# A tuned six-layer attention kernel: another order of the pieces inside a half, with the first split, the last output product and the first input moved

## The diff under test

It gives other slots to the pieces of PE, ACT and DVE inside a step. In PE's step the second slot comes after the weighted sum and the third after the scores; in ACT's step the squares go ahead of the mask, the inverse norms follow the mask directly, and the copy of the weighted sum (gather) goes ahead of the second values copy; in DVE's step two pieces of the softmax part change places with pieces of the feed-forward part. The lag of the inverse norms itself stays 2. The rest:

- The output product of the last half, eight matmuls after the last step, is laid in pieces into the five steps that only drain the pipeline; one matmul stays behind.
- The high part of the gated block's first input is written by ACT, and half 0 of that input is prepared ahead of the last weighing of the top 2 block; the split of the second gated weight set is done earlier.
- The first splits of the layer weights (v and qk0) leave the place ahead of the gated loop and stand in its last two groups, their low parts on DVE and no longer on POOL (GpSimd).
- Between the gated block and the layers, ACT writes the high part of the unshifted input and loads its function table before it copies the output; DVE clears pbd earlier.

```diff
-WEIGHTED_AT = 2
-PE_AT = dict(out=((3, 3), (4, 1), (4, 3), (4, 3)), centre=(5, 0), var=(5, 3), gates=((6, 2), (6, 3), (6, 3)), ups=((6, 3), (7, 0), (7, 3)), down=(7, 3))
-ACT_AT = dict(square=(5, 4), scale=(6, 2), gates=(7, 0), high=(7, 5), v=(12, 5), qk0=(13, 5), qk1=(2, 5))
-DVE_AT = dict(attended=(5, 0), apply=(5, 4), ups=((6, 4), (7, 2), (7, 2)), out=(7, 4))
+WEIGHTED_AT = 1
+PE_AT = dict(out=((4, 0), (4, 0), (4, 2), (4, 3)), centre=(5, 0), var=(5, 2), gates=((6, 1), (6, 2), (6, 2)), ups=((6, 2), (7, 0), (7, 2)), down=(7, 3))
+ACT_AT = dict(square=(5, 4), scale=(6, 1), gates=(7, 0), high=(7, 5), v=(12, 5), qk0=(13, 5), qk1=(2, 5))
+DVE_AT = dict(attended=(5, 1), apply=(5, 4), ups=((7, 0), (7, 2), (7, 2)), out=(7, 4))
...
+            def last_output(l, k, slot):
+                if slot == 0:
+                    first = min(2 * (k - STEPS), k - STEPS + 2)
+                    if first == 0:
+                        pe.wait_ge(S["f_v2"], l * NH + 1)
+                    attention_out(l, NH - 1, first, min(2 * (k - STEPS) + 2, k - STEPS + 3))
...
                 if k >= STEPS:
-                    return
+                    return last_output(l, k, slot)
...
                     between(l, k, 0)
-                    between(l, k, 1)
                     if live(l, k, "weighted"):
...
-                    between(l, k, 2)
+                    between(l, k, 1)
                     if live(l, k, "scores"):
                         scores(*of(l, k, "scores"))
+                    between(l, k, 2)
                     between(l, k, 3)
...
-            attention_out(l, 1, 0, HP)
+            attention_out(l, 1, HP - 1, HP)
...
+            for j in range(NH):
+                act.wait_ge(R1["add"], (E - 1) * NH + j + 1)
+                activate(half(x_high, j), half(x_res, j), ACT.Copy).then_inc(S["c2_xh"], 1)
...
+            nc.scalar.preload_act_table_set("natural_log_exp_and_others")
             for j in range(NH):
                 act.wait_ge(S["c2_out"], j + 1)
                 activate(half(v, j), bank(6 + j), ACT.Copy).then_inc(S["c2_v"], 1)
+                act.wait_ge(S["c2_out"], NH)
+                act.wait_ge(S["c2_v"], j + 1)
+                activate(half(xs_high, j)[0:DH, :], half(v, j)[0:DH, :], ACT.Copy).then_inc(S["a_xh"], 1)
...
+                    if k < STEPS:
+                        squares(l, k)
                     if live(l, k, "mask"):
                         mask(*of(l, k, "mask"))
-                    if k < STEPS:
-                        squares(l, k)
+                    if live(l, k, "inverse"):
+                        inverse_norms(*of(l, k, "inverse"))
                     if k < STEPS and k % HP < TH:
                         values(l, k // HP, 2 * (k % HP))
-                    if live(l, k, "inverse"):
-                        inverse_norms(*of(l, k, "inverse"))
...
+            def first_split(n):
+                dve.wait_ge(S["in_w" + n], 16)
+                a, b = l2_parts["w" + n]
+                nc.vector.tensor_copy(w_high[:, a:b], l2w[:, a:b]).then_inc(S["split_h"], 1)
+                dve.wait_ge(S["split_h"], list(SPLITS).index(n) + 1)
+                tt(w_low[:, a:b], l2w[:, a:b], w_high[:, a:b], ALU.subtract).then_inc(S["split_" + n], 1)
...
-            gated_in(0)
+            top2(r1)
+            gated_first(1)
             gated_in(1)
-            gated_split(1)
-            for n, at in SPLITS.items():
-                if at >= SPLIT_AT:
-                    dve.wait_ge(S["in_w" + n], 16)
-                    a, b = l2_parts["w" + n]
-                    nc.vector.tensor_copy(w_high[:, a:b], l2w[:, a:b]).then_inc(S["split_h"], 1)
             for g in range(GU):
                 e, j = divmod(g, NH)
+                if g in (GU - 2, GU - 1):
+                    first_split(("v", "qk0")[g - GU + 2])
...
-                if isinstance(l, int) and l == 0:
-                    nc.vector.tensor_copy(high[0:DH, :], half(v, j)[0:DH, :]).then_inc(S["a_xh"], 1)
...
+                    feed_forward(l, k, 0)
                     if live(l, k, "turned"):
                         turned(*of(l, k, "turned"))
+                    feed_forward(l, k, 1)
                     if live(l, k, "sums"):
                         sums(*of(l, k, "sums"))
-                    feed_forward(l, k, 0)
-                    feed_forward(l, k, 1)
                     if k < STEPS:
                         turn(l, k)
                     feed_forward(l, k, 2)
-                    feed_forward(l, k, 3)
                     if live(l, k, "front"):
                         front(*of(l, k, "front"))
+                    feed_forward(l, k, 3)
                     feed_forward(l, k, 4)
...
-            link(nc.vector.memset(pbd, 0.0))
-            dve.wait_ge(S["c2_v"], 1)
+            dve.wait_ge(S["c2_out"], NH)
...
-            for n, at in SPLITS.items():
-                if at >= SPLIT_AT:
-                    split_weights(0, n)
```

More of the change, by code:

```diff
@@ L1001, in steps @@
                     feed_forward(l, k, 4)
+                    if live(l, k, "gather"):
+                        gather(*of(l, k, "gather"))
                     if k < STEPS and k % HP < TH:
                         values(l, k // HP, 2 * (k % HP) + 1)
-                    if live(l, k, "gather"):
-                        gather(*of(l, k, "gather"))
                     feed_forward(l, k, 5)
-            nc.scalar.preload_act_table_set("natural_log_exp_and_others")
             steps(0, 0, SPLIT_AT)
@@ L1235, in top2, with gated_half, gated_first @@
                     weigh(g - 2)
-                    if r is r1 and g == E:
-                        gated_split(0)
+                    if r is r1 and g in (E, E + 3):
+                        gated_split((g - E) // 3)
+                    if r is r1 and g == E + 5:
+                        link(nc.vector.memset(pbd, 0.0))
                 weigh(NH * E - 2)
+                if r is r1:
+                    gated_first(0)
                 weigh(NH * E - 1)
-            top2(r1)
+            def gated_half(e, j):
+                gate = gate_c[:, e * ROWS + j * HR:e * ROWS + (j + 1) * HR]
+                tt(by_row(half(xgs[:, e % 2, :], j)), by_row(half(x_res, j)), per_row(gate), ALU.mult)\
+                    .then_inc(S["xg_whole"], 1)
+                dve.wait_ge(S["xg_whole"], XG_MIXED + e * NH + j + 1)
+                nc.vector.tensor_copy(half(xg_high[:, e % 2, :], j), half(xgs[:, e % 2, :], j)).then_inc(S["xg_high"], 1)
+            def gated_first(j):
+                dve.wait_ge(R1["add"], (E - 1) * NH + j + 1)
+                gated_half(0, j)
+                dve.wait_ge(S["c2_xh"], j + 1)
+                tt(half(x_low, j), half(x_res, j), half(x_high, j), ALU.subtract).then_inc(S["c2_xl"], 1)
             def gated_in(e):
@@ L1246, in gated_in @@
                 for j in range(NH):
[L1247 to L1256, removed]
-            gated_in(0)
-            gated_in(1)
-            gated_split(1)
-            for n, at in SPLITS.items():
-                if at >= SPLIT_AT:
-                    dve.wait_ge(S["in_w" + n], 16)
-                    a, b = l2_parts["w" + n]
-                    nc.vector.tensor_copy(w_high[:, a:b], l2w[:, a:b]).then_inc(S["split_h"], 1)
+                    gated_half(e, j)
+            def first_split(n):
[6 more added lines that the diff above has]
+            gated_first(1)
+            gated_in(1)
             for g in range(GU):
                 e, j = divmod(g, NH)
+                if g in (GU - 2, GU - 1):
+                    first_split(("v", "qk0")[g - GU + 2])
                 for c in range(FC):
@@ L1422, in _ @@
                 split_shifted(0, j)
-            link(nc.vector.memset(by_row(xs[DH:P, :])[:, :, 0:1], 0.0))
+            nc.vector.memset(by_row(xs[DH:P, :])[:, :, 0:1], 0.0)
             steps(0, 0, SPLIT_AT)
```

## The program it belongs to

```python
x = x + L0_ffn(L0_cond(x))                       # LoRA layer, then 8 mixed weight sets
x = x + L1_ffn(L1_cond(x))                       # top 2 of 8 experts, gelu
# block 2: gated mix of 8 experts and a shared one, then six layers
outs = einsum('be,ebsd->bsd', gating, (silu(h @ Wg) * (h @ Wu)) @ Wd)
x2 = (1 - sg) * outs + sg * ((silu(h @ Sg) * (h @ Su)) @ Sd)
for i in range(6):
    q, k, v = split(shift_tokens(x2) @ Wqkv[i])  # 16 heads of 64
    q, k = l2norm(q) * q_scale, l2norm(k) * k_scale     # then rotated by position
    attn = softmax(mask(q @ k.T * 8))            # windows of 32
    x2 = (attn @ v) @ Wo[i] + x2
    s = shift_tokens(x2)
    xn = (s - mean(s)) / sqrt(var(s) + 1e-5) * g + b
    a, gate = split(xn @ W1[i] + b1)
    x2 = (a * gelu(gate)) @ W2[i] + b2 + x2
x = x + x2
x = x + L3_ffn(L3_cond(x))                       # pooling with softmax, top 2 of 8 experts
```

## Baseline

| what | number |
|---|---|
| median of 3 runs | 1306.22 us |
| the profiled execution: its time, its span | 1304.98 us, 1303.2 us |
| PE busy, share of the span | 1203.4 us, 92% |
| DVE busy | 958.7 us, 74% |
| ACT busy | 702.5 us, 54% |
| POOL busy | 833.2 us, 64% |
| mean granted TensorE clock | 0.962 |
| PE busy in the ninth and tenth of 40 slices (32.6 us each) | 7 and 8 tenths |
| load of the block 3 weights (region_b, 2068 KB), issue to landing | 7.8 us |
| load of a part of the layer weights (l2w, 512 KB), issue to landing | 4.3 us |
| window 330 to 370 us (gated block): PE busy | 40.00 us |
| window 700 to 740 us (a layer): PE busy, granted clock | 39.58 us, 1.00 |
| window 1150 to 1190 us (last steps): PE busy, granted clock | 29.46 us, 0.88 |

### Its profile

One profiled execution on the slowest core, in us unless ns is written; L12 is line 12 of the kernel. 1 busy time (PEld: TensorE's weight loads), 2 busy tenths in 40 slices (PEclk: granted clock), 3 DMA queues, 4 the chain that ended last, 5 costly groups with the idle time before them and its releaser, 6 DMA issues.

```text
span 1303.2 us, 35701 instructions
## 1 busy us (share of the span) xinstructions
PE 1203.4 (92%) x14162; PEld 800.6 (61%) x14162; DVE 958.7 (74%) x1979; ACT 702.5 (54%) x1317; POOL 833.2 (64%) x690
## 2 busy tenths in 40 slices
PE   8899999978999888999989998999899989996687
PEld 4586758767787656565646565656556555653465
DVE  2583458876777678797888887888788887882476
ACT  1002058854555456765656666666566756661475
POOL 0243433246888799887778687878787878760043
PEclk9897999989999989999999999999999999997799
DMA  8001000030110001211211221122112211101000
GB/s 353 1 1 49 25 1 1 1 147 26 49 49 25 1 10 26 49 38 34 58 31 37 44 63 31 23 52 53 35 31 45 51 36 34 40 15 17 1 1 17
DMA packets 111842, 52.14 MB, mean 40 GB/s; under 512 B 105528, under 2 KB 105656, under 8 KB 111056
## 3 DMA queue, kind: packets, MB, share of 16 engines
q1 hardware_dynamic: 111696, 49.97, 14.4%
HBM read 36.83 MB, written 0.52 MB: 29 GB/s over the span
## 4 chain that ended last, share of the span: by engine, by line
PE 71%; DVE 9%; issue 7%; ACT 6%; POOL 5%; DMA 1%; SPq 0%; POOLq 0%; ACTq 0%; DVEq 0%
PE ps L351 71%; ACT scratch L806 3%; POOL x_res L1467 2%; ACT region_h L806 1%; POOL ghid_low L1467 1%; DVE scratch L1045 1%; DVE srow L1045 1%; POOL scratch L1467 1%; DVE ps L1045 1%; DVE smax L1325 1%; DVE y L1048 1%; DVE ps L1048 1%; POOL region_h L1467 0%; DMA w<-in_w 0%; ACT norm L806 0%
## 5 line engine op out<-in xcount | busy, mean ns | idle before, releaser
L806 ACT ACTIVATE scratch<-ps 128x512 f32<-128x512 f32 x310 | 176.4, 593 | 190.8 <-PE ps L351 169.9
L1467 POOL TENSOR_TENSOR ghid_low<-region_h,ghid_high 128x512 fp32r<-128x512 f32 x94 | 129.8, 1409 | 121.7 <-ACT ghid_high L806 120.4
L1467 POOL TENSOR_TENSOR scratch<-scratch,trig 128x512 f32<-128x512 f32 x96 | 123.0, 1281 | 42.9 <-DVE scratch L1309 42.9
L806 ACT ACTIVATE region_h<-ps 128x512 f32<-128x512 f32 x144 | 85.5, 596 | 117.4 <-PE ps L351 115.6
L1467 POOL TENSOR_TENSOR swp_odd<-swp_odd,trig 128x512 f32<-128x512 f32 x96 | 123.0, 1281 | 39.6 <-DVE swp_odd L1309 39.1
L1467 POOL TENSOR_TENSOR x_res<-x_res,scratch 128x512 f32<-128x512 f32 x48 | 64.8, 1354 | 120.5 <-DVE scratch L1048 88.4
L351 PEld LDWEIGHTS ps<-w,region_a 128*64 128x64 f32 x1536 | 85.2, 140 | 57.8 <-issue 56.6
L351 PE MATMUL ps<-w,region_a 128*64 128x128 f32 x1536 | 109.0, 285 | 10.2 <-DMA w<-probt 9.1
L351 PE MATMUL ps<-xs_high,w_high 128*128 128x512 f32 x192 | 89.5, 466 | 22.5 <-issue 13.8
L806 ACT ACTIVATE ghid_high<-region_h 128x512 fp32r<-128x512 f32 x168 | 101.7, 627 | 0.0
L351 PE MATMUL ps<-scratch,const 128*32 128x64 f32 (+1 forms) x3096 | 92.6, 256 | 7.9 <-DVE scratch L1309 5.0
(11 more groups left out here) (223 smaller groups left out, 3174.2 us busy)
## 6 DMA issues: line engine op xcount, KB each, us to landing
l2w<-in_l SPq DMA_DIRECT2D x24, 512.0 KB, 4.3
region_a<-in_gw SPq DMA_DIRECT2D x9, 768.0 KB, 4.3
w<-probt SPq DMA_DIRECT2D x192, 32.0 KB
w<-probt_odd SPq DMA_DIRECT2D x192, 32.0 KB, 1.9
region_b<-in_l SPq DMA_DIRECT2D x1, 4612.0 KB, 25.4
region_a<-in_ew SPq DMA_DIRECT2D x2, 2048.0 KB, 12.7
l2w<-in_l SPq DMA_DIRECT2D x6, 576.0 KB, 5.0
region_b<-in_l SPq DMA_DIRECT2D x1, 2068.0 KB, 7.8
```

Of the source, the lines that this page charges most:

```text
L806: return nc.scalar.activation(out, in_, func, **kw)
L1467: return nc.gpsimd.tensor_tensor(out, a, b, op)
```

## On the chip

Change in run time: -1.0%.

The kernel after took 1293.45 us (median of 4 runs, 1288.49 to 1296.42), the kernel before beside it 1305.46 us: a ratio of 0.9899, with a 95% interval of 0.987 to 0.9928. The profiled execution of the kernel after took 1296.42 us (span 1294.6 us), so it is the slowest of the four; the one of before took 1304.98 us (span 1303.2 us). The ratios of the experiments are to the kernel before as it ran again beside them: 1309.61 us (median of 19 runs) for experiments 1 to 4, 1311.47 us (of 7) for 5 and 6; these ratios differ by up to 0.3% from the quotients of the medians.

A forecast was written before the change was run, and what follows sets the result against it. The prediction took TensorE as the bound in the layers, with time to win where it runs dry. Its terms 2 + 6 + 5 - 1 + 7.5 = 19.5, say 20 us, gave 1286 us, range 1274 to 1296 us.

The forecast's parts named there:

- three places: Where TensorE runs dry: passage into the layers 6 us, entry into the gated block 5 less 1, end 7.5 us.
- the entry into the gated block: Before the gated products: splits moved to the block's end save 5 us, less 1 us the splits may cost there.
- the passage into the layers: Between gated block and layers: high copies to ACT, weight splits off POOL, about 4.2 us left on DVE; 6 us saved.
- the reason given at the entry: Ahead of the gated block, DVE waited for layer weights loaded behind 7.8 and 4.3 us transfers, making no gated product.
- The rival to the other side: In 12 halves of the layers, TensorE waits 3 us each for ACT's copies: 36 us lost, 1324 us; slower: 0.04.
- The new order itself: Inside each half of the layers: can win at most about 10 us over all layers; 2 us counted.
- The last output product: After the last step: seven of eight bare matmuls move into transfer gaps, 8.8 us at most, 7.5 us counted.
- the sum of 20 us: Whole kernel: 2 + 6 + 5 - 1 + 7.5 = 19.5, said as 20 us, giving 1286 us.

The follow-up runs named there:

- experiments 1 to 4: Kernel after with two clears, 1283.63 us; kernel before with two instructions behind loop, 1315.22; kernel after with old in-half order, 1299.11; output product put back, 1296.67.
- 5 and 6: Kernel after with 200 clears ahead of DVE's loop, 1296.52 us; kernel after with two clears and v and qk0 high casts before gated loop, 1284.32 us.

## Review

### Why the prediction held, and the step in it that failed

The kernel was predicted at 1286 us (1274 to 1296), faster, and took 1293.45 us against 1305.46 us. It became faster because TensorE ran dry for less time at three places: in the profiled executions the stage with the entry into the gated block became 6.3 us shorter, the passage into the layers with the first half 8.5 us and the end 6.6 us, 21.4 us in all; the layers took 11.2 us of that back. The direction held by the mechanism named, the shorter stalls at the edges. The range held by its width: one step failed outright and cost about 11 us, the reason given at the entry was false, and terms were mis-sized.

- **The main cause of the distance to 1286 us: the layers.** The prediction looked only at what the new order of the pieces could win, at most the waits that an order can remove, and took a gain of 2 us over all the layers. It did not ask what an edit ahead of the loop does to the loop. Instead the ten halves between the first and the last copy of xs_high grew from 610.4 to 621.6 us, 11.2 us. The cause is the place of DVE's loop body in its program. The change left 676 instead of 678 instructions ahead of it; from then on DVE stood still for about 6 us at each of four loop edges, and PE waited up to 1.9 us for it. Two one-column clears at the head of DVE's program, nothing else, brought the ten halves back to 610.6 us and the kernel from 1293.45 to 1283.63 us (ratio to before from 0.9899 to 0.9806). Taking two instructions away ahead of the loop of the kernel before made that one slower, by a ratio of 1.0069 (1.0036 to 1.0102), with 6.7 us of such waits and 622.7 us in the ten halves. Neither needs the new order. The size of the loss varies: with the idle the ten halves took between 617.5 us (the output product put back, the same code in the layers) and 624.4 us (the old order put back), so it cost 7 to 14 us.
- **How 2 us of waiting cost 3.** The wait of PE for y came to 7.3 us behind the four edges, the loss was 11.2 us. After one such wait the granted clock was 0.66 and 0.77 in the next two windows of 3 us, where it was 1.00 in the kernel with the two clears, so TensorE also lost speed behind it.
- **The rival to the other side** was a wait of PE for the copies of ACT in each half, with 36 us lost. It did not come; all waits for ACT together fell from 7.1 to 5.5 us in 480 us, and to 6.7 us in the kernel with the two clears. The real danger was a wait for DVE, once per pass.
- **The new order itself**, counted at 2 us over the layers, is worth 4.4 us, all in the passage and the first half, where the pipeline fills: 110.7 us with the old order there and 106.3 us with the new. In the ten later halves it is worth nothing (610.6 against 610.4 us).
- **The passage into the layers**, counted at 6 us, gave 4.1 us: from 114.8 to 110.7 us with the old order kept. The 2.30 and 2.49 us pieces of DVE did vanish. Part of what the chain showed ran beside PE's last gated matmuls, which ended about 3 us after the point from which I counted (the last copy of y starts at 445.3 us, not at 442.5 us).
- **The entry into the gated block**, counted at 5 us less 1 us, gave 6.3 us with all that the change does there. The prediction's reason was that DVE waited there for layer weights still being loaded. That step failed: both parts had landed at 289.2 and 290.5 us, and DVE was busy without a wait until it cast them at 294.59 us. What held up the first gated product was DVE's own work: the split of the second gated set (0.95 and 2.70 us) and the casts (1.28 us). PE's wait of 4.7 us for that product vanished, and the splits in the last groups cost nothing that shows. With the two casts alone put back ahead of the gated loop the stage was 2.7 us longer, less than half of the gain; that the rest came from the split and the earlier input is read from the trace and was not isolated. So the number came out near for a wrong reason.
- **The last output product**, whose move out of the bare stretch after the last step was counted at 7.5 us, gave less: put back behind the last step, the final stage took 129.5 us against 126.1 us, 3.4 us (from the kernel before to the one after, 6.6 us). The product fell from 8.72 us to one matmul of 1.14 us, but the nine feed-forward matmuls behind it took 10.90 us, with a clock of 0.50 from 1198 to 1202 us, where they took 8.01 us behind the bare block. In the kernel before, the block took 10.08 us and the nine behind it 9.44 us, at a clock of 0.72 where they began, so the worth of the move depends on where the clock rises and falls. The step that failed is the silent one that what follows keeps its speed.

Without the idle, in the kernel with the two clears, the span is 1282.2 us against 1303.2 us, 21.0 us less. So the sum of 20 us was nearly right for a kernel without the idle, and partly by luck, as its terms erred in both directions.

The idle fits what the Trainium skill states, page Runtime: NRT & Kernel Launch, section Instruction fetch mechanics: a taken branch whose target lies outside the two pages that the sequencer holds must wait for a fetch. The traces agree as far as they go: 46 packets on the instruction queue with the idle of about 6 us, 26 without; from 628 to 642 us, around one edge, 3 packets, and none from 640 to 650 us in the kernel before, around the same edge. The kernels with 4.8 to 6.0 us of idle have three packets at an edge, the one with 3.5 us has two. What stays open is where the borders of such pages lie here; no run shows them. Nor did any run show why the idle is 6.0 us in two pieces after 676 instructions in the new order, 4.8 to 5.0 us in one in the old order, and 3.5 us after 876.

### What to carry to other kernels

When a kernel keeps a loop, an edit far ahead of it can change what the loop's edge costs: compare the "issue" idle at each engine's loop edge and the packets of the instruction queue before crediting or blaming the edit itself, and try a few idle instructions ahead of the loop. An engine with slack absorbs such an idle up to a limit (3.5 us here, not 4.8), so a small shift can cost nothing or some 10 us (7 to 14 here). Matmuls that run bare may bring the clock up for what follows; count the stretch behind them too when you move them into gaps. And before you say that an engine waits for a load, put the landing time beside the start of the instruction that reads it: here the loads had landed 4 us or more before.

### What was not expected of the hardware

- Two instructions more or fewer ahead of DVE's loop turn an idle of 4.8 to 6.0 us per edge off or on (678 and 676), in both orders of the body; with 200 more than 676 it is 3.5 us.
- PE's own loop edge costs 3.4 to 4.1 us in every kernel here, and none of the moves changed that.
- The same nine feed-forward matmuls took 8.01 to 9.44 us behind a bare block of eight (8.01 behind one of 8.72 us, 9.44 behind one of 10.08 us), and 9.78 to 11.02 us without it.
- The early part of the program, to the first u_high, took between 173.3 and 178.7 us in profiled runs whose code there is nearly the same, so differences of a few microseconds between totals say little, while the stage from there to the last y agreed within 0.2 us in kernels with the same code (261.9 to 262.1 us).
